# Node-row gathers that fetch 125 rows instead of 128 in a graph and mixture-of-experts kernel

## Chip, cores and metric

The kernel runs on one core of one Trainium2 chip. The metric is the device time of one execution in microseconds (us), taken as the median of several runs. Engines are named as the profile names them: PE is TensorE, PEld its weight loads, DVE is VectorE, ACT is ScalarE, POOL is GpSimd, SP is SyncE.

## What is computed

Two blocks with residuals work on 3125 nodes of 256 features. The first sums messages over 53,125 edges, sorted by their target node, with one of eight weight matrices for each edge type. The second is a layer of 16 experts of which each node uses two.

```
def _L0_gnn_ref(node_repr, weight, bias, edge_index, edge_types):
    h_all = jnp.einsum('ni,roi->rno', node_repr, weight)
    src, dst = (edge_index[0], edge_index[1])
    msgs = h_all[edge_types, src]
    messages = jax.ops.segment_sum(msgs, dst, num_segments=node_repr.shape[0])
    return messages + bias
...
x = x + _L0_gnn_ref(_layernorm(x), L0_gnn_weight, L0_gnn_bias, edge_index, edge_type_8)
x = x + _L0_ffn_ref(_layernorm(x)[None], L0_ffn_gate_w, L0_ffn_gate_b, L0_ffn_w1, L0_ffn_w2, L0_ffn_w3)[0]
```

## The kernel before

**Tables.** The normalized nodes are written to the HBM table `x_tab` once, each node as 512 numbers of fp16 (a high and a low half, 1 KiB a row).

**Chunks and groups.** The edges are cut into 425 chunks of `CE` = 125 edges, 17 chunks (`TC`) for each of 25 turns. A turn belongs to one tile of 125 nodes. The 17 chunks of a turn form six groups g0 to g5 (`GROUPS`): five of three chunks and one, g5, of two.

**Gathers.** POOL runs `gather_turn` (line 481): for each group it waits until DVE has put the group's node numbers into `idx`, and then issues one indirect DMA per chunk at line 487. Chunk c lands in `got[:, c, :]` and counts up the semaphore `gathered[c]` by 16. `idx` has 128 rows, of which DVE fills the first 125; the last three stay at zero from a memset at line 756, so these rows fetch node 0. Every reader of `got` in this stage takes rows 0 to 124 (`got[0:CE, ...]` at line 1265). `got` has room for one turn: a group's gather for turn t+1 is issued after the group's sum of turn t is taken.

**Sums.** PE's `window` (line 1255) waits for the `gathered` semaphores of a group's chunks and multiplies each chunk with a matrix of zeros and ones (`hot`, made by DVE at line 891), four matmuls a chunk, into a PSUM bank of the group. DVE's `add_window` adds the bank to `store` at line 909 and at line 911 copies the same group's node numbers for the next turn to `idx`, which lets POOL go on.

**Order of a turn.** PE: groups g3, g4, g5; the transposes of the second norm; g0 of the next turn; the gate's logits; `messages` (line 1277, 48 matmuls of the finished tile with the weights); g1 and g2 of the next turn. DVE: `low_tile` (line 923), the adds of g3, g4, g5, g0, g1, `add_tile`, the add of g2. After the add of g2 ACT takes the finished tile (line 634), `low_tile` follows on DVE, and then PE's next `messages`. POOL gathers in the order of the adds: g3, g4, g5 and g0 of the turn after as one batch of 11 gathers, and then g1 and g2, six gathers.

**Other POOL gathers.** After the turns POOL gathers the experts' input rows (line 521) and their outputs (lines 557 and 568), all of 128 rows. Plain DMAs of 125-row tiles are issued in two pieces, of 112 and of 13 rows (`SPREAD`, lines 48, 386, 397, 428 and 460).

Of the kernel before, what the change touches and what calls it, by code (L numbers as in the profile page):

```python
# [48 lines left out]
CE = 125  # L49
# [41 lines left out]
def build(nc, x, src, dst, etype, w_rel, b_rel, gate_w, gate_b, w1, w2, w3, out):  # L91
    x_tab = nc.dram_tensor("x_tab", (NODES, 2 * DIM), F16, kind="Internal").ap()
# [4 lines left out]
    with ExitStack() as ctx:  # L97
        def sb(name, shape, dt=F32):
            return ctx.enter_context(nc.sbuf_tensor(name, shape, dt))

        def sem(name):
            return ctx.enter_context(nc.semaphore(name))
# [62 lines left out]
        idx = sb("idx", [P, TC], I32)  # L165
        got = sb("got", [P, TC, 2 * DIM], F16)
# [118 lines left out]
        gathered = [sem(f"gathered{c}") for c in range(TC)]  # L285
# [180 lines left out]
        def _(pool):  # L466
# [14 lines left out]
            def gather_turn(n):  # L481
                for g, (c0, c1) in enumerate(GROUPS):

                    pool.wait_ge(idx_ready, n * NG + g + 1)
                    pool.sem_inc(gathers_begun, 1)
                    for c in range(c0, c1):
                        nc.gpsimd.indirect_dma_start(  # L487
                            got[:, c, :], None, x_tab,
                            bass.IndirectOffsetOnAxis(ap=idx[:, c:c + 1], axis=0)).then_inc(gathered[c], 16)

            for n in range(X_LOADS):
                pool.wait_ge(rows_stored[n], 2 * 16)
            gather_turn(0)
            pool.wait_ge(counts_ready, 5)
            visits = pool.value_load(n_visits[0:1, 0:1], min_val=TILES, max_val=TILES * TILES * GEN_W)
            with pool.Fori(1, visits) as n:
                gather_turn(n)
# [961 lines left out]
```

## Time and profile before

| | before |
|---|---|
| median of 3 runs | 1295.97 us (1294.93 to 1298.34) |
| profiled execution, its own time | 1299.05 us |
| span of the profiled execution, first to last instruction | 1297.4 us |
| mean granted TensorE clock | 0.795 |
| POOL busy | 667.5 us, 51% |
| DMA packets | 93629, 145.98 MB |

The span is what the rows below are measured in; 1.65 us of the profiled execution lie outside it. A row of a timeline gives the start in us from the span's start, the duration, engine, line and operation, output and inputs, a count where neighbours were merged, and in brackets the engine's idle time before it with what ended it.

### The profile page before, as it was taken

To read this page: it belongs to the slowest core of one execution; us is meant where nothing else is said; L and a number is where in the kernel's file an instruction comes from. 1 tells how busy PE (TensorE), PEld (TensorE's weight loads), DVE (VectorE), ACT (ScalarE), POOL (GpSimd) and SP (SyncE) were. 2 spreads that over 40 slices of the span, in tenths; PEclk is the share of its full clock that TensorE was granted. 3 is DMA by queue.
4 is the path that set the end of the run, shared out by engine and by line. 5 is a ranking of instruction groups with operands and counts; after the bars stand their busy time and mean duration, and the time that the engine had idled before them with its cause. 6 is when DMAs were issued, how large, how long until landed. Compare 5 with 4: busy or idle time off the path is not lost.

```text
span 1297.4 us, 19196 instructions
## 1 busy us (share of the span) xinstructions
PE 833.0 (64%) x4904; PEld 682.4 (53%) x4905; DVE 610.2 (47%) x1597; ACT 347.2 (27%) x397; POOL 667.5 (51%) x621
## 2 busy tenths in 40 slices
PE   1265667676666776667766667337897988897600
PEld 1144455555555554455555556326786876786500
DVE  6654455445555544444544555764343433333432
ACT  5502222233322222222233333312232222222200
POOL 1365545555455555554555442056444577738373
PEclk9867777777777777777777778768998988898955
DMA  9433333333333222232222321316625365454244
GB/s 225 145 112 102 105 97 101 105 99 105 112 107 96 76 76 77 77 97 69 73 77 77 93 69 33 117 57 218 203 66 185 101 191 168 150 194 103 88 131 125
DMA packets 93629, 145.98 MB, mean 113 GB/s; under 512 B 13367, under 2 KB 67595, under 8 KB 93610
## 3 DMA queue, kind: packets, MB, share of 16 engines
q0 software_dynamic: 25968, 70.94, 19.5%
q1 hardware_dynamic: 50794, 59.48, 14.3%
q10 hardware_dynamic: 16848, 15.34, 3.7%
q8 instruction: 7, 0.11, 0.0%
q14 instruction: 12, 0.10, 0.0%
HBM read 109.90 MB, written 33.98 MB: 111 GB/s over the span
## 4 chain that ended last, share of the span: by engine, by line
PE 29%; issue 23%; DVE 17%; another core or an unknown queue 9%; DMA 6%; DVEq 6%; ACT 4%; POOL 4%; ACTq 1%; SPq 0%; POOLq 0%
PE ps L1277 10%; PE ps L1265 7%; PE ps L1399 6%; PE ps L1381 4%; DVE part L923 4%; DMA y_tab<-ffn 3%; DVE hot L891 3%; ACT part L634 2%; POOL x_sb L557 2%; DVE store L909 2%; DVEq L909 2%; DMA acc<-in_x 1%; POOL store L568 1%; PE ps L1407 1%
## 5 line engine op out<-in xcount | busy, mean ns | idle before, releaser
L487 POOL DMA_INDIRECT got<-x_tab,idx x425 | 403.1, 949 | 380.4 <-DVE idx L911 232.8
L1265 PE MATMUL ps<-hot,got 125*128 125x256 f16 x1700 | 287.8, 324 | 142.8 <-issue 118.6
L1265 PEld LDWEIGHTS ps<-hot,got 125*128 125x128 f16 x1700 | 185.8, 114 | 237.7 <-issue 190.5
L909 DVE TENSOR_TENSOR store<-store,ps 128x512 f32 x150 | 102.9, 686 | 292.9 <-PE ps L1265 221.8
L1277 PE MATMUL ps<-part 128*128 128x256 f32 x1152 | 190.8, 341 | 25.0 <-DVE part L923 25.0
L1277 PEld LDWEIGHTS ps<-part 128*128 128x128 f32 x1152 | 186.0, 251 | 27.6 <-DVE part L923 27.6
L1399 PE MATMUL ps<-part,operands 128*128 x696 | 181.8, 411 | 1.8 <-DVE operands L1156 1.8
L1399 PEld LDWEIGHTS ps<-part,operands 128*128 128x128 f32 x696 | 132.3, 197 | 28.8 <-issue 2.7
L923 DVE SCALAR_TENSOR_TENSOR part<-store,part 128x256 fp32r<-128x256 f32 x192 | 102.9, 613 | 66.6 <-issue 40.6
L619 ACT ACTIVATE dev<-mv,eps 125x1 f32<-125x1 f32 x25 | 7.4, 295 | 469.0 <-DVE mv L938 451.3
L1381 PE MATMUL ps<-part,operands 128*128 x696 | 102.2, 298 | 39.9 <-DVE operands L1166 36.3
L891 DVE TENSOR_SCALAR hot<-key_row,pass,drel 125x256 f16<-125x256 f16 x425 | 123.7, 352 | 7.4 <-issue 7.0
L1381 PEld LDWEIGHTS ps<-part,operands 128*128 128x128 f32 x696 | 90.8, 199 | 43.9 <-issue 43.9
L634 ACT ACTIVATE part<-store 128x2048 fp32r x24 | 94.1, 3920 | 72.1 <-DVE store L909 72.1
L510 POOL TENSOR_TENSOR part<-store,part 128x2048 fp32r<-128x2048 f32 (+1 forms) x28 | 97.7, 3490 | 2.3
L508 POOL TENSOR_SCALAR part<-store 128x2048 fp32r<-128x2048 f32 (+1 forms) x28 | 41.4, 1479 | 103.8 <-PE ps L1399 86.9
L699 ACT CAST operands<-ps 128x512 fp32r<-128x512 f32 x58 | 34.0, 586 | 193.4 <-DVE ffn L1162 128.3
L1166 DVE TENSOR_TENSOR operands<-ps,operands 128x512 fp32r<-128x512 f32 x58 | 40.1, 692 | 85.4 <-ACT operands L699 82.7
L1298 PE MATMUL ps<-gw_sb,x2T 128*125 128x16 f32 x100 | 22.4, 341 | 81.4 <-ACT x2T L628 81.4
L521 POOL DMA_INDIRECT x_sb<-x_tab,oct_idx x64 | 61.0, 953 | 23.4 <-issue 17.1
L1298 PEld LDWEIGHTS ps<-gw_sb,x2T 128*125 128x125 f32 x100 | 19.8, 280 | 88.5 <-ACT x2T L628 88.5
L1162 DVE COPY ffn<-ps 128x256 f32<-128x256 f32 x58 | 24.6, 424 | 87.4 <-PE ps L1381 40.6
(198 smaller groups left out, 740.3 us busy)
## 6 DMA issues: line engine op xcount, KB each, us to landing
store<-in_L_ffn_w SPq DMA_DIRECT2D x48, 512.0 KB
xs_tab<-x_sb SPq DMA_DIRECT2D x16, 512.0 KB
y_tab<-ffn SPq DMA_DIRECT2D x9, 896.0 KB
ffn<-xs_tab ACTq DMA_DIRECT2D x59, 128.0 KB
y_tab<-ffn ACTq DMA_DIRECT2D x58, 128.0 KB
got<-x_tab,idx POOLq DMA_INDIRECT x425
acc<-in_x SPq DMA_DIRECT2D x5, 560.0 KB
x_tab<-got SPq DMA_DIRECT2D x5, 560.0 KB
```

The lines of the kernel that those rows point to most:

```text
L487: nc.gpsimd.indirect_dma_start(got[:, c, :], None, x_tab, bass.IndirectOffsetOnAxis(ap=idx[:, c:c + 1], axis=0)).then_inc(gathered[c], 16)
L510: nc.gpsimd.tensor_tensor(part[:, 2 * k + 1, at:at + cols], whole, high.bitcast(F32), ALU.subtract).then_inc(done, 1)
L521: nc.gpsimd.indirect_dma_start(xg[:, u, :], None, x2_tab, bass.IndirectOffsetOnAxis(ap=oct_idx[:, u:u + 1], axis=0)).then_inc(oct_got[u // ...
L634: nc.scalar.activation(high, buffer(v, 0, P * RELS).rearrange("p k (n r) -> p k r n", r=RELS), ACT.Copy, scale=1.0 / SCALE).then_inc(tile_ ...
L891: v.tensor_scalar(hot[0:CE, g % HOT, c - GROUPS[g][0], :], key_row[0:CE, :], pass0[0:CE, 0:1], drel[0:CE, bass.ds(turn * TC + c, 1)], ALU. ...
L909: v.tensor_tensor(window, window, ps[:, WIN_BANK[g], :].rearrange("p (k n) -> p k n", k=KT), ALU.add).then_inc(win_added, 1)
L923: last = v.scalar_tensor_tensor(out=low[:, k, rels, :], in0=whole_sums[:, rels, :], scalar=1.0 / SCALE, in1=high[:, k, rels, :].bitcast(F3 ...
L1265: last = mm(ps[:, WIN_BANK[g], k * KEYS:(k + 1) * KEYS], got[0:CE, c, a * DIM + k * P:a * DIM + (k + 1) * P], hot[0:CE, g % HOT, c - c0, : ...
L1277: last = mm(ps[:, bank, 0:DIM], (high, low)[a][:, k, r, :], wT[:, b, k, r * DIM:(r + 1) * DIM], start=(r == 0 and k == 0 and a + b == 0), ...
L1298: last = mm(ps[0:TP, GATE_BANK, 0:EXPERTS], x2T[:, k, :], gw_sb[:, k, :], start=(k == 0), stop=(k == KT - 1))
L1381: last = mm(ps[:, Y_BANK, 0:DIM], hidT[:, a, k, :], part3[:, bass.ds(at + b, 1), k, :].rearrange("p a n -> p (a n)"), start=(k == 0 and a ...
L1399: last = mm(ps[:, UP_BANK + w, :], xsT[:, a, k, :], part12[:, bass.ds(at + b, 1), w, k, :].rearrange("p a n -> p (a n)"), start=(k == 0 an ...
```

## The change

The gathers at line 487 name rows 0 to 124 of their destination and of the list of node numbers, instead of all 128. The number of gathers, their order, their semaphores and all their readers stay as they are.

```
     for c in range(c0, c1):
         nc.gpsimd.indirect_dma_start(
-            got[:, c, :], None, x_tab,
-            bass.IndirectOffsetOnAxis(ap=idx[:, c:c + 1], axis=0)).then_inc(gathered[c], 16)
+            got[0:CE, c, :], None, x_tab,
+            bass.IndirectOffsetOnAxis(ap=idx[0:CE, c:c + 1], axis=0)).then_inc(gathered[c], 16)
```

## Rows read from the trace of the kernel before

**Rows 1.** The page: span, busy time of each engine, DMA queue of POOL's gathers.

```profile
span 1297.4 us, 19196 instructions
...
PE 833.0 (64%) x4904; PEld 682.4 (53%) x4905; DVE 610.2 (47%) x1597; ACT 347.2 (27%) x397; POOL 667.5 (51%) x621
...
q0 software_dynamic: 25968, 70.94, 19.5%
```

**Rows 2.** The page: chain that ended last, by engine.

```profile
PE 29%; issue 23%; DVE 17%; another core or an unknown queue 9%; DMA 6%; DVEq 6%; ACT 4%; POOL 4%; ACTq 1%; SPq 0%; POOLq 0%
```

**Rows 3.** The page, groups by line: busy, mean ns of one, idle before.

```profile
L487 POOL DMA_INDIRECT got<-x_tab,idx x425 | 403.1, 949 | 380.4 <-DVE idx L911 232.8 <-issue 147.3 <-DVE n_wins L869 0.3
...
L909 DVE TENSOR_TENSOR store<-store,ps 128x512 f32 x150 | 102.9, 686 | 292.9 <-PE ps L1265 221.8
```

**Rows 4.** Timeline of one turn, all engines, from one add of g3 to the next.

```profile
507.04 0.68 DVE L909 TENSOR_TENSOR store<-store,ps 128x512 f32 x1
507.18 7.38 PE L1277 MATMUL ps<-part 128*128 128x256 f32 x48 [0.76 <-DVE part L923]
...
508.60 0.94 POOL L487 DMA_INDIRECT got<-x_tab,idx  x1 [4.99 <-DVE idx L911]
...
521.07 0.94 POOL L487 DMA_INDIRECT got<-x_tab,idx  x1 [0.30 <-issue]
...
524.86 0.69 DVE L909 TENSOR_TENSOR store<-store,ps 128x512 f32 x1 [11.70 <-PE ps L1265]
...
526.41 0.94 POOL L487 DMA_INDIRECT got<-x_tab,idx  x1 [4.40 <-DVE idx L911]
...
527.78 0.69 DVE L909 TENSOR_TENSOR store<-store,ps 128x512 f32 x1 [0.39 <-issue]
...
528.72 3.92 ACT L634 ACTIVATE part<-store 128x2048 fp32r x1 [0.99 <-DVE store L909]
...
530.41 1.47 PE L1265 MATMUL ps<-hot,got 125*128 125x256 f16 x12 [0.56 <-DVE hot L891]
...
532.84 4.29 DVE L923 SCALAR_TENSOR_TENSOR part<-store,part 128x256 fp32r<-128x256 f32 x8 [2.72 <-issue]
...
537.04 0.69 DVE L909 TENSOR_TENSOR store<-store,ps 128x512 f32 x1
...
538.61 0.94 POOL L487 DMA_INDIRECT got<-x_tab,idx  x1 [5.00 <-DVE idx L911]
```

**Rows 5.** Timeline of PE in the same turn, behind the messages.

```profile
514.41 1.56 PE L1265 MATMUL ps<-hot,got 125*128 125x256 f16 x11
516.42 0.27 PE L1265 MATMUL ps<-hot,got 125*128 125x256 f16 x1 [0.46 <-issue]
...
524.17 5.32 PE L1265 MATMUL ps<-hot,got 125*128 125x256 f16 x33 [0.34 <-issue]
```

**Rows 6.** Timeline of the turn before, the same three places.

```profile
477.22 8.53 PE L1277 MATMUL ps<-part 128*128 128x256 f32 x48 [1.16 <-DVE part L923]
...
491.13 0.95 POOL L487 DMA_INDIRECT got<-x_tab,idx  x1 [0.30 <-issue]
...
494.86 0.69 DVE L909 TENSOR_TENSOR store<-store,ps 128x512 f32 x1 [11.48 <-PE ps L1265]
```

**Rows 7.** Timeline of the last turn, whose batch has 8 gathers.

```profile
777.12 7.25 PE L1277 MATMUL ps<-part 128*128 128x256 f32 x48 [1.16 <-DVE part L923]
...
778.53 0.94 POOL L487 DMA_INDIRECT got<-x_tab,idx  x1 [5.01 <-DVE idx L911]
...
787.29 0.94 POOL L487 DMA_INDIRECT got<-x_tab,idx  x1 [0.30 <-issue]
...
790.60 0.69 DVE L909 TENSOR_TENSOR store<-store,ps 128x512 f32 x1 [7.49 <-remote]
```

**Rows 8.** Chain in order of time, second turn: a gather from issue to landing.

```profile
88.68 2.50 DMA got<-x_tab,idx
```

**Rows 9.** Line 487 alone: shortest, median and longest gather instruction.

```profile
L487 POOL DMA_INDIRECT got<-x_tab,idx x425: 940/946/1282, 48.5 to 787.3; - x142
```

## The prediction

> **What bounds the kernel now.** I read the page first, then the chain of waits, then one turn of the timeline. The page shows no engine full: PE is busy for 64% of the span and POOL for 51% [rows 1]. The chain that ended last has 23% "issue" and 9% "another core or an unknown queue" [rows 2], so a good part of it is waiting that busy times don't tell. The groups by line say where: the add at line 909 waits 221.8 us in total for PE's group sums, while the gathers of line 487, 949 ns each, wait 232.8 us for node numbers from DVE [rows 3]. POOL has room, and DVE waits for PE.
>
> The timeline of one turn shows the circle. From one add of g3 to the next 30.00 us pass (507.04 to 537.04) [rows 4]. In it: 1.56 us after the add of g3 POOL starts a batch of 11 gathers, one every 1.25 us ((521.07 - 508.60) / 10), whose last instruction ends at 522.01. At 524.86, 2.85 us after that end, DVE's add of g1 starts, after 11.70 us of idleness. Then the add of g2 (527.78), ACT's copy of the tile (528.72, 3.92 us), `low_tile` (532.84, 4.29 us) and the next add of g3 follow without slack: 12.18 us from the add of g1 to the add of g3. Sum: 1.56 + 13.41 + 2.85 + 12.18 = 30.00.
>
> What is not plain is why the add of g1 starts so late. PE's messages end at 514.56, and the matmuls of g1 are recorded right behind them, 11 of 12 from 514.41 on. But then PE slows down, with single matmuls and "issue" gaps, until 524.17, where 33 run in one stretch [rows 5]. Three turns tell what the end of that stretch hangs on. In the turn before, the messages took 8.53 us instead of 7.38, but the add of g1 came 17.64 us after their start (here 17.68), and 2.78 us after the batch's last gather instruction had ended (here 2.85) [rows 4, 6]. These two candidates move together. In the last turn they part: its batch has 8 gathers, three fewer, and the add of g1 comes 13.48 us after the messages' start, 4.2 us earlier, of which 3 x 1.25 = 3.75 us are the missing gathers; it is 2.37 us after the batch's end [rows 7]. So I read the batch of gathers, not PE's own work, as what the turn waits for: while gathers are in flight PE's group sums reach DVE late, and they come through about when the last gather has landed. A gather lands 2.50 us after its issue [rows 8], or 1.55 us after its instruction ends. What couples the two engines the trace doesn't say.
>
> **What the change does.** Bytes: a gather moves 125 KiB instead of 128 KiB, 2.3% less. 425 gathers save 1.3 MB of the queue's 70.94 MB [rows 1]; alone that is nothing, as no stage is bound by bytes.
>
> The DMA engines: the queue shows 25,968 packets for 70.94 MB [rows 1]. At 131,072 bytes a gather these are 541 gathers, so 48 packets each, three for each of 16 engines: shares of 8 rows. 125 rows cannot be dealt into 16 equal shares; 5 is the largest number up to 16 that gives equal ones, of 25 rows. Either fewer engines take equal shares, or 16 take unequal ones. Every gather in this trace has the packets of equal shares, and I take equal shares again: five engines. The packets of the queue took 19.5% of 16 engines' span, 0.195 x 16 x 1297.4 = 4048 engine-us, or 57.1 for each MB; a gather of 0.131 MB costs 7.48 engine-us, 0.47 us on each of 16 engines. With five engines it is 7.48 x 125/128 / 5 = 1.46 us on each. The landing is later by 0 (if unequal shares keep 16 engines) to 0.99 us. I take 0.8, near the upper end, as that end counts the wait of each packet in full, though the packets of one engine follow one another.
>
> The Trainium skill bears on this, page "DMA: Bandwidth & Descriptors", section "Why a DMA increments its semaphore by 16 and not by 1": the number of engines is the largest up to 16 that divides the slowest dimension, with the example that 100 partitions run on 10 engines; for 125 that would be 5. The same section names an exception, some direct copies from GpSimd that keep 16 engines with unequal shares; by it the landing term would be zero. No row here shows a gather of another size than 128.
>
> The POOL instruction: 940 to 1282 ns, median 946, whatever else goes on [rows 9]. The trace has no gather of other than 128 rows, so its price with 125 is bounded from both sides. If it follows the number of rows it falls by 0.949 x 3/128 = 0.022 us. If all of it follows the rows per engine it grows by 0.949 x (25/8 - 1) = 2.02 us. I take no change, the row that is there, and keep both ends.
>
> **Where it lies.** A later landing is not covered by the wait of PE for the rows themselves: the last gather of g0 is issued at 521.07 and lands by 523.6, and PE needs it at 530.41, 6.8 us later [rows 4, 8]. By that wait 0.8 us would be hidden, and this cover would be gone only beyond 6.8 us. But by the circle above the batch's end, landing included, is on the path of each turn. So each of the 24 turns after the first gets 0.8 us longer: 24 x 0.8 = 19 us. A longer instruction counts 11 times in a turn, as the batch has 11 gathers; the six of g1 and g2 lie beside ACT's copy and `low_tile`, with 5.00 us of POOL idleness behind them [rows 4]. No wait is added, and nothing moves past another queue.
>
> **Sum.** Span 1297.4 + 19.2 = 1316.6; the profiled execution has 1.65 us beside the span and ran 3.1 us over the median, so 1316.6 + 1.65 - 3.1 = 1315 us.
>
> **Rivals.**
> *No change: 1296 us.* Either the 16 engines stay, with unequal shares, or the circle is wrong and PE's slow stretch is its own matter, so that the 6.8 us of slack swallow the later landing. For it: the chain calls that stretch "issue", with no wait on a gather. Against it: the last turn [rows 7]. It decides if the landing moves by less than about 0.2 us (24 x 0.2 = 5 us).
> *Faster: 1290 us.* The instruction gets shorter with the rows, 0.022 us, and the landing stays: 11 x 0.022 x 24 = 5.9 us. For it: the batch is on the path. Against it: the instruction's time hardly varies, 940 to 946 ns from the shortest to the median [rows 9], as though it were made of fixed steps.
> *Much slower: POOL's instruction grows with the rows per engine.* Its place is line 487. At a quarter of the full growth, 0.50 us, a turn gets 11 x 0.50 + 0.8 = 6.3 us longer: 24 x 6.3 = 152, 1448 us. Beyond 5.00 / 6 = 0.83 us the idle time behind g1 and g2 is used up, and all 17 gathers count: at the full growth 17 x (1.25 + 2.02) + 4.4 = 60 us a turn, 24 x 30 = 720 us more, about 2015 us. A variant without a longer instruction: if the same five engines serve every gather, 1.46 us of work come every 1.25 us, the batch ends another 10 x 0.21 = 2.1 us later, and with the 0.99 the sum is 24 x 3.1 = 74 us, 1370 us. For it: nothing in the trace fixes what the 949 ns are made of. Against it: the change touches only the last three rows.
>
> **How the numbers follow.** Five engines at an unchanged instruction, 1315 us: 0.33. Much slower, 1370 us and up: 0.30. No change: 0.26. Faster: 0.11. A measurement of this kernel tells about 0.3% (3.9 us) from no change; so faster has 0.11, same 0.26, slower 0.63. The range starts at 1288 us, just under the faster case, and ends at 1450 us, at a quarter of the full growth; above it about 0.16 is left, below it 0.03. The likeliest case alone would lie between 1304 (a third of a us of later landing) and 1320 us.
>
> **What the profile after would show.** Right: line 487 still at 0.95 us and one gather every 1.25 us; the landing of a gather at about 3.3 us after its issue; queue q0 with 69.6 MB; the add of g1 about 3.6 us after the batch's last instruction has ended, and a turn of 30.8 us. Wrong: a turn of 30.0 us (landing hidden or 16 engines kept); an instruction of clearly more than 0.95 us, with POOL's idle time before g3 gone; or a turn that gets longer while the add of g1 no longer follows the batch's end, in which case the circle was misread.

## The result, and the profile after

| | before | after |
|---|---|---|
| median, run side by side | 1298.31 us (1294.93 to 1303.42) | 1202.34 us (1198.00 to 1204.08) |
| profiled execution, its own time | 1299.05 us | 1201.7 us |
| span of the profiled execution | 1297.4 us | 1200.0 us |
| mean granted TensorE clock | 0.795 | 0.807 |

The ratio is 0.926, with a 95% interval of 0.924 to 0.928. The change makes the kernel 7.4% faster. The forecast was 1315 us, in a range of 1288 to 1450.

The page of the kernel after, with span, busy times, the queue of POOL's gathers and the chain by engine; it answers to [rows 1, 2]:

```profile
span 1200.0 us, 19196 instructions
...
PE 787.3 (66%) x4904; PEld 660.5 (55%) x4905; DVE 619.4 (52%) x1597; ACT 349.2 (29%) x397; POOL 788.0 (66%) x621
...
q0 software_dynamic: 59968, 70.11, 24.1%
...
PE 27%; POOL 21%; issue 19%; DMA 12%; DVE 10%; ACT 4%; DVEq 2%; another core or an unknown queue 2%; ACTq 1%; POOLq 0%; SPq 0%
```

POOL is busy for 120 us more in a span that is 97 us shorter, and its share of the chain goes from 4% to 21%. "Another core or an unknown queue", on a single core a release that the profile couldn't place, falls from 9% to 2%.

The groups by line of the kernel after (busy time and mean of one, then the idle time before them); the first and the last answer to [rows 3]:

```profile
L487 POOL DMA_INDIRECT got<-x_tab,idx x425 | 523.2, 1231 | 173.1 <-issue 153.6 <-DVE idx L911 19.5
L1265 PE MATMUL ps<-hot,got 125*128 125x256 f16 x1700 | 279.6, 332 | 199.6 <-DMA got<-x_tab,idx 160.9 <-DVE hot L891 37.7 <-issue 0.6
...
L909 DVE TENSOR_TENSOR store<-store,ps 128x512 f32 x150 | 103.0, 687 | 190.9 <-PE ps L1265 142.8 <-issue 48.0
```

The PE line before the change, in the same view:

```profile
L1265 PE MATMUL ps<-hot,got 125*128 125x256 f16 x1700 | 287.8, 324 | 142.8 <-issue 118.6 <-DVE hot L891 16.8 <-DMA got<-x_tab,idx 6.1
```

Three things turned round. A gather instruction takes 1231 ns instead of 949. POOL waits 19.5 us for DVE's node numbers instead of 232.8. And PE's group sums, which lost 118.6 us to "issue" and 6.1 us to waiting for rows, now wait 160.9 us for rows and lose 0.6 us to "issue". Before, POOL waited for the circle; now the circle waits for POOL.

One turn of the kernel after, in the timeline (add of g0, messages, PE's sums of g1 and g2, three gathers, the adds of g1 and g2, ACT's copy, `low_tile`, the add of g3, the next messages); it answers to [rows 4, 5]:

```profile
450.54 0.69 DVE L909 TENSOR_TENSOR store<-store,ps 128x512 f32 x1 [0.78 <-issue]
450.61 7.20 PE L1277 MATMUL ps<-part 128*128 128x256 f32 x48
...
456.70 1.21 POOL L487 DMA_INDIRECT got<-x_tab,idx  x1 [0.30 <-issue]
...
457.65 2.79 PE L1265 MATMUL ps<-hot,got 125*128 125x256 f16 x24
458.21 1.21 POOL L487 DMA_INDIRECT got<-x_tab,idx  x1 [0.30 <-issue]
459.64 0.69 DVE L909 TENSOR_TENSOR store<-store,ps 128x512 f32 x1 [7.45 <-issue]
459.73 1.21 POOL L487 DMA_INDIRECT got<-x_tab,idx  x1 [0.30 <-issue]
...
462.65 0.69 DVE L909 TENSOR_TENSOR store<-store,ps 128x512 f32 x1 [0.38 <-PE ps L1265]
...
463.59 3.89 ACT L634 ACTIVATE part<-store 128x2048 fp32r x1 [0.99 <-DVE store L909]
...
467.68 4.29 DVE L923 SCALAR_TENSOR_TENSOR part<-store,part 128x256 fp32r<-128x256 f32 x8 [2.69 <-ACT part L634]
...
471.88 0.69 DVE L909 TENSOR_TENSOR store<-store,ps 128x512 f32 x1
...
476.85 6.18 PE L1277 MATMUL ps<-part 128*128 128x256 f32 x48
```

From one start of the messages to the next 26.24 us pass. POOL's 17 gathers at one every 1.515 us ((459.73 - 456.70) / 2) make 25.8 us, so POOL's pace all but sets the turn. Where the 3.8 us went is plain in one place. The messages end at 457.81, g1's sum follows without a gap, and the add of g1 starts at 459.64, 1.83 us behind the messages. Before, it started 10.30 us behind them (524.86 - 514.56). From there to the add of g3 12.24 us pass, against 12.18 before, so nothing moved in that stretch. What the turn gives back lies behind it: the next messages start 4.97 us after the add of g3 (476.85 - 471.88), where they started 0.14 us after it [rows 4], as PE waits for POOL's rows.

What stood there before was not PE's work. The twelfth matmul of g1 is recorded at 516.42 [rows 5], and DVE still waited until 524.86, 8.2 us after its end. The windows of the kernel before show PE over that stretch (busy time and count of PE, PEld, DVE, ACT and POOL, then the granted clock, the DMA share and GB/s):

```profile
516.00:518.00 2.00, 0.76 (x4) 0.31 (x4) 0.00 (x0) 0.00 (x0) 1.62 (x2) 1.00 0.35 92
518.00:520.00 2.00, 0.61 (x3) 0.19 (x2) 0.00 (x0) 0.00 (x0) 1.39 (x3) 1.00 0.33 105
520.00:522.00 2.00, 0.98 (x3) 0.21 (x2) 0.00 (x0) 0.00 (x0) 1.70 (x2) 0.64 0.44 127
522.00:524.00 2.00, 1.16 (x3) 0.23 (x3) 0.00 (x0) 0.00 (x0) 0.01 (x1) 0.50 0.26 70
```

In the first 4 us the granted clock is at its full 2.4 GHz, in the last 2 us at 1.2 GHz, and PE issues three or four matmuls in 2 us at either. The same stretch in PE's timeline:

```profile
518.54 0.27 PE L1265 MATMUL ps<-hot,got 125*128 125x256 f16 x1 [0.92 <-issue]
519.24 0.27 PE L1265 MATMUL ps<-hot,got 125*128 125x256 f16 x1 [0.43 <-issue]
...
522.04 0.39 PE L1265 MATMUL ps<-hot,got 125*128 125x256 f16 x1 [0.31 <-issue]
522.74 0.39 PE L1265 MATMUL ps<-hot,got 125*128 125x256 f16 x1 [0.31 <-issue]
```

The matmuls start 0.70 us apart at both clocks, so the clock is not what holds PE up. PE is held up, and its finished sums reach DVE late. After the change that hold-up is gone in every turn of this profile: the add of g1 comes 1.82 or 1.83 us behind the messages.

How much of the 97.4 us of span lies in the turns, the last add of g1 tells. Before, it started at 790.60 [rows 7]; after:

```profile
695.08 0.69 DVE L909 TENSOR_TENSOR store<-store,ps 128x512 f32 x1 [7.45 <-issue]
```

That is 95.5 us earlier, so all but 1.9 us of the gain lies in the turns. The last gather is no such mark: before, it started 3.3 us ahead of this add (787.29), and after, it starts 4.7 us behind it (699.74).

### The profile page after: what moved, and what is told of

Same layout as the page of the kernel before. It is cut to its first block, busy times and chain, and to the rows that moved or that the text cites. A ratio compares the mean times of both kernels' runs of the same rounds, so it can differ in the third digit from the quotient of the medians.

```text
span 1200.0 us, 19196 instructions
## 1 busy us (share of the span) xinstructions
PE 787.3 (66%) x4904; PEld 660.5 (55%) x4905; DVE 619.4 (52%) x1597; ACT 349.2 (29%) x397; POOL 788.0 (66%) x621
## 2 busy tenths in 40 slices
DMA packets 127629, 145.14 MB, mean 121 GB/s; under 512 B 46092, under 2 KB 102445, under 8 KB 127610
## 3 DMA queue, kind: packets, MB, share of 16 engines
q0 software_dynamic: 59968, 70.11, 24.1%
## 4 chain that ended last, share of the span: by engine, by line
PE 27%; POOL 21%; issue 19%; DMA 12%; DVE 10%; ACT 4%; DVEq 2%; another core or an unknown queue 2%; ACTq 1%; POOLq 0%; SPq 0%
POOL got L487 19%; PE ps L1399 8%; DMA got<-x_tab,idx 6%; PE ps L1277 6%; PE ps L1381 6%; PE ps L1265 4%; DMA y_tab<-ffn 3%; ACT part L634 2%; POOL x_sb L557 2%; PE ps L1407 1%; DMA acc<-in_x 1%; DVE part L923 1%; DVE store L909 1%; DMA x_tab<-got 1%
## 5 line engine op out<-in xcount | busy, mean ns | idle before, releaser
L487 POOL DMA_INDIRECT got<-x_tab,idx x425 | 523.2, 1231 | 173.1 <-issue 153.6
L1265 PE MATMUL ps<-hot,got 125*128 125x256 f16 x1700 | 279.6, 332 | 199.6 <-DMA got<-x_tab,idx 160.9
L1277 PE MATMUL ps<-part 128*128 128x256 f32 x1152 | 158.1, 301 | 0.0
L1277 PEld LDWEIGHTS ps<-part 128*128 128x128 f32 x1152 | 154.9, 210 | 0.1
L891 DVE TENSOR_SCALAR hot<-key_row,pass,drel 125x256 f16<-125x256 f16 x425 | 128.6, 398 | 8.8 <-issue 6.0
L1176 DVE TENSOR_TENSOR ffn<-ffn,ps 128x512 f32<-128x512 f32 x58 | 39.7, 685 | 54.9 <-PE ps L1399 33.5
L641 ACT COPY store<-store x25 | 56.2, 2246 | 0.0
```

The costliest lines, as they stand in the source:

```text
L487: nc.gpsimd.indirect_dma_start(got[0:CE, c, :], None, x_tab, bass.IndirectOffsetOnAxis(ap=idx[0:CE, c:c + 1], axis=0)).then_inc(gathered[c ...
L641: nc.scalar.copy(buffer(v + 1, 0, BK - TK), buffer(v, TK, BK)).then_inc(moved_on, 1)
L891: v.tensor_scalar(hot[0:CE, g % HOT, c - GROUPS[g][0], :], key_row[0:CE, :], pass0[0:CE, 0:1], drel[0:CE, bass.ds(turn * TC + c, 1)], ALU. ...
L1265: last = mm(ps[:, WIN_BANK[g], k * KEYS:(k + 1) * KEYS], got[0:CE, c, a * DIM + k * P:a * DIM + (k + 1) * P], hot[0:CE, g % HOT, c - c0, : ...
L1277: last = mm(ps[:, bank, 0:DIM], (high, low)[a][:, k, r, :], wT[:, b, k, r * DIM:(r + 1) * DIM], start=(r == 0 and k == 0 and a + b == 0), ...
```

## The experiments

125 rows change several things at once: the engines that share a gather, the three unused rows that all fetch node 0, the instruction's time, and so the pace. Three theories on what frees PE: **A**, a gather that takes all 16 engines holds PE up and one on five doesn't; **B**, the pace of the gathers, one every 1.25 us against 1.52; **C**, the rows of node 0. All kernels have the kernel before as their base, and each ratio is to that kernel on the same chip. "Pace" is the time from one gather's start to the next inside a train, read from POOL's timeline.

**126 rows, 14 engines.**

```
- got[:, c, :], ... idx[:, c:c + 1]
+ got[0:126, c, :], ... idx[0:126, c:c + 1]
```

> Gathers of 126 rows: 125 used ones and one unused row that asks for node 0; 126 is 14 x 9, so 14 engines with 9 rows each instead of 5 with 25. Theory A (all 16 engines taken by every gather is what holds PE up): the instruction stays near 0.95 us and gathers come every 1.25 to 1.3 us, and two engines stay free, so the add of g1 comes 1.8 us behind the messages as after the change; the turn is then no longer set by POOL at 17 x 1.28 = 21.8 us but by what is next, and the run takes 1080 to 1190 us. A softer form of A (any gather that takes most of the engines does it): like before the change, 1290 to 1300 us. Theory B (the pace: gathers every 1.52 us leave PE alone, every 1.25 us don't): 1290 to 1300 us. Theory C (the three unused rows of 128, which all fetch node 0, do it): one such row left, so somewhere between, 1200 to 1300 us.

Measured: 1304.4 us, ratio 1.001 (0.999 to 1.002). The instruction takes 1.00 us (median) and the pace is 1.31 us, so the batch of 11 is 0.6 us longer than before; nothing else changed. The strict form of A and C's "in between" are gone.

**Three other unused rows.**

```
- v.memset(idx[:, :], 0)
+ v.tensor_copy(idx[:, :], token_i[:, 2 * TILES:].to_broadcast([P, TC]))   # row p asks for node p
```

> Gathers of 128 rows as before the change, but the three unused rows ask for nodes 125, 126 and 127 instead of three times node 0. Theory C (same address three times in a gather): the stall is gone, the add of g1 comes about 1.8 us behind the messages; POOL's pace of 1.25 us then gives 1080 to 1190 us. Theories A and B: no change, 1290 to 1300 us, the add 9 to 10 us behind the messages.

Measured: 1302.2 us, ratio 1.000 (0.998 to 1.002). C falls.

**112 rows, 16 engines, none unused.** The turns after the first use `got[0:112]` and `idx[0:112]` at line 487.

> Gathers of 112 rows from the second turn on (rows 112 to 124 keep what the first turn fetched, so this kernel leaves a tenth of the edges' values out from then on); 112 is 16 x 7, so all 16 engines with 7 rows each, and no row is unused. Theory A: stalled as before, the add of g1 9 to 10 us behind the messages, 1280 to 1300 us. Theory B: gathers every 1.25 us or a little less, so the same, 1280 to 1300 us. Theory C (unused rows of node 0): stall gone, 1080 to 1190 us. Instruction: near 0.95 us if engines set it, about 0.83 us if rows do (0.949 x 112 / 128).

Measured: 1301.9 us, ratio 0.998 (0.996 to 0.9995), pace 1.24 us. C falls again, A and B stand.

**128 rows with a pause behind each.**

```
  nc.gpsimd.indirect_dma_start(got[:, c, :], ...)
+ nc.gpsimd.memset(pace[:, :], 0.0).then_inc(paced, 1)      # pace: 128 x 128 f32
+ pool.wait_ge(paced, n * TC + c + 1)
+ pool.sem_inc(pace_seen, 1)
```

> Gathers of 128 rows as before the change, but behind each POOL clears 128 numbers per partition and waits for that, about 0.2 to 0.4 us, so that a gather begins every 1.5 to 1.65 us instead of 1.25. Theory B (pace): PE's stall is gone, the add of g1 comes about 1.8 us behind the messages, and the run takes 17 x 1.5 to 1.65 us a turn, 1190 to 1270 us. Theory A (the gather's 16 engines) and C (rows of node 0): the batch of 11 gathers takes 3 to 4.4 us longer and the add still comes behind its last landing, so 1298 + 24 x 3 to 4.4 = 1370 to 1405 us.

Measured: 1425.4 us, ratio 1.094 (1.091 to 1.097). The pause is longer than meant, a gather every 1.95 to 2.1 us, and 17 of them alone make 34 us. So the time says nothing on A or B, but the groups by line do:

```profile
L1270 PE MATMUL ps<-hot,got 125*128 125x256 f16 x1700 | 325.2, 366 | 377.4 <-DMA got<-x_tab,idx 356.3 <-DVE hot L896 21.0
```

With 16 engines and 128 rows PE waits for rows and no longer for "issue". The add of g1, too, is back at 1.82 us behind the messages (they end at 521.76, it starts at 523.58). That speaks against A.

**128 rows with short pauses.** Each gather has a memset of its own slice behind it, and only the first gather of a group waits for the memsets before it.

```
+ pool.wait_ge(paced, n * TC + c0)                          # once per group
  nc.gpsimd.indirect_dma_start(got[:, c, :], ...)
+ nc.gpsimd.memset(pace[:, c, :], 0).then_inc(paced, 1)     # 8 x f16, or 120 bytes, per partition
```

> Gathers of 128 rows, and behind each a POOL memset of 8 numbers per partition, which nothing waits for within a turn: about 0.1 us, so a gather begins every 1.35 to 1.40 us instead of 1.25 (92 to 95 rows a us). Theory A (a gather on 14 or 16 engines holds PE up): the add of g1 stays 9 to 10 us behind the messages, 1300 to 1340 us. Theory B in the form that the first four runs leave (a pace that PE bears lies between 82 rows a us, after the change, and 91, the 112 rows): still stalled, so also 1300 to 1340 us; a threshold at another point than thought would show as a time of 23 to 24 us a turn, 1130 to 1170 us.

> Gathers of 128 rows with a POOL memset of 120 bytes per partition behind each, about 0.2 us: a gather every 1.46 to 1.55 us (83 to 88 rows a us), as after the change, but each on 16 engines. Theory B (pace): the stall is gone or nearly so, the add of g1 1.8 to 4 us behind the messages, 1190 to 1240 us. Theory A (engines): the batch of 11 takes 2.3 to 3.3 us longer and the add still comes behind its last landing, 1355 to 1380 us.

Measured: 1201.0 us with the small memset, ratio 0.927 (0.924 to 0.930), and 1226.6 us with the larger, 0.945 (0.942 to 0.949). POOL's timeline with the small one:

```profile
499.30 0.95 POOL L491 DMA_INDIRECT got<-x_tab,idx  x1 [0.79 <-POOL pace L494]
...
500.56 0.95 POOL L491 DMA_INDIRECT got<-x_tab,idx  x1 [0.18 <-issue]
...
501.81 0.95 POOL L491 DMA_INDIRECT got<-x_tab,idx  x1 [0.18 <-issue]
...
503.67 0.95 POOL L491 DMA_INDIRECT got<-x_tab,idx  x1 [0.79 <-POOL pace L494]
```

The memset hides in the gap that each gather has behind it, so three gathers still come 1.25 us apart; then the wait makes it 1.86 us. The mean is (503.67 - 499.30) / 3 = 1.46 us. On 16 engines and with all 128 rows this gives the time of the change, so A, which had 1300 to 1340 us here, falls. PE is not as free as after the change, though: the add of g1 comes 1.8 to 7.7 us behind the messages, from turn to turn. That the two times are so near is in part chance. My number for this run had been 1300 to 1340 us, since I had not seen that the wait would weigh more than the memset.

**85 rows on five engines, 64 rows on 16.** As for 112 rows, with 85 and 64.

> Gathers of 85 rows from the second turn on (rows 85 to 124 keep what the first turn fetched; a third of the edges' values is left out from then on): 5 engines with 17 rows each. By the instructions seen so far (933, 949, 1001 and 1231 ns for 7, 8, 9 and 25 rows an engine) some 1.08 us, a gather every 1.39 us, 61 rows a us. Theory A: five engines, no stall; POOL's pace gives 17 x 1.39 = 23.7 us a turn, 1130 to 1160 us. Theory B by gathers a us: 1.39 is close to 1.32, where the 126 rows stalled, so the stall may be back, 1290 to 1310 us; B by rows a us (61 is below 82): no stall, 1130 to 1160 us.

> Gathers of 64 rows from the second turn on (rows 64 to 124 keep what the first turn fetched; half of the edges' values is left out from then on): all 16 engines with 4 rows each. The instruction about 0.89 us, a gather every 1.19 us, 54 rows a us. Theory A (every gather on 16 engines): stalled, 1280 to 1300 us. Theory B by gathers a us: stalled, 1280 to 1300 us. Theory B by rows or bytes a us (54 is far below 82): no stall, and POOL's pace of 20.2 us a turn is no longer the limit either, 1060 to 1130 us.

Measured: 1247.2 us for 85 rows, ratio 0.962 (0.959 to 0.966), pace 1.41 us, in between; 1288.8 us for 64 rows, ratio 0.993 (0.991 to 0.995), pace 1.21 us, held up as before. Its last add of g1 starts at 790.03, as before the change (790.60); what it saves lies behind the turns, where it ran fewer instructions (18,976 in all instead of 19,196). Half the bytes don't free PE. So it is gathers per microsecond that count, not rows or bytes. The rows of the 64-row kernel show how (first gather of a batch of 11 and the add of g1 behind it, then the same of the last turn, whose batch has 8):

```profile
478.37 0.91 POOL L487 DMA_INDIRECT got<-x_tab,idx  x1 [5.21 <-DVE idx L911]
...
494.58 0.69 DVE L909 TENSOR_TENSOR store<-store,ps 128x512 f32 x1 [11.64 <-remote]
...
777.98 0.91 POOL L487 DMA_INDIRECT got<-x_tab,idx  x1 [5.24 <-DVE idx L911]
...
790.03 0.69 DVE L909 TENSOR_TENSOR store<-store,ps 128x512 f32 x1 [7.47 <-remote]
```

From the first gather to the add 16.21 us pass with 11 gathers and 12.05 with 8. With 126 rows, at a pace of 1.31 us instead of 1.21:

```profile
478.66 1.00 POOL L487 DMA_INDIRECT got<-x_tab,idx  x1 [4.36 <-DVE idx L911]
...
495.04 0.69 DVE L909 TENSOR_TENSOR store<-store,ps 128x512 f32 x1 [11.87 <-remote]
...
780.78 1.00 POOL L487 DMA_INDIRECT got<-x_tab,idx  x1 [4.38 <-DVE idx L911]
...
792.96 0.69 DVE L909 TENSOR_TENSOR store<-store,ps 128x512 f32 x1 [7.67 <-PE ps L1265]
```

16.38 and 12.18 us. Before the change it was 16.26 and 12.07 [rows 4, 7]. Theory **D**, to be tested next: while gathers come faster, each takes up (16.3 - 12.1) / 3 = 1.4 us of something that PE's results must also pass, whatever its rows, its engines and the pace at which POOL issues it.

**Even paces of 128 rows.** Memsets behind each gather again, but the waits look back a whole turn, so that they hold nothing up. First two memsets, of 8, 40 or 60 bytes:

```
+ pool.wait_ge(paced, n * (2 * TC) - 2 * (TC - c1))         # once per group, memsets of the turn before
  nc.gpsimd.indirect_dma_start(got[:, c, :], ...)
+ for u in range(2):
+     nc.gpsimd.memset(pace[:, c, u, :], 0).then_inc(paced, 1)
```

> Gathers of 128 rows, behind each two POOL memsets of 8 bytes per partition (0.12 us each), and no wait that holds POOL up within a turn: a gather every 1.35 us all through the turn. Theory D, formed from the runs so far (in five kernels PE's updates come through 15.6 to 15.8 us after the start of a batch of 11 and 11.5 us after that of 8, whatever the rows, the engines or the pitch: so each gather takes up 1.40 us of something that PE's updates must also pass): 1.35 is under 1.40, a queue builds, PE is held up again, and the run takes 1240 to 1300 us. A rival, E (only an unbroken fast batch behind a pause does harm; an even pace is good at any pitch): 17 x 1.35 + 0.3 = 23.3 us a turn; 1200 us is 24 turns of 26.1 us and 574 us of other stages, so 574 + 24 x 23.3 = 1130 to 1140 us.

> As the run before, with memsets of 40 bytes: a gather every 1.40 to 1.42 us. Theory D: just at the 1.40 us that a gather takes up, so little or no queue; 17 x 1.41 + 0.3 = 24.3 us a turn, 574 + 24 x 24.3 = 1150 to 1170 us; it should beat both kernels. If 5 engines and 16 are alike, it may also be held up as the 85 rows were at 1.41 (1247 us). Theory E: 1150 to 1165 us.

> As the two runs before, with memsets of 60 bytes: a gather every 1.44 to 1.46 us. Theory D: clear of 1.40, no queue, PE's updates of the messages at once; 17 x 1.45 + 0.3 = 25.0 us a turn, 574 + 24 x 25.0 = 1165 to 1180 us. Theory A (engines), already unlikely: 1350 us or more.

Measured: 1302.4 us (ratio 1.004, 1.002 to 1.005), 1303.6 us (1.005, 1.003 to 1.007) and 1290.1 us (0.995, 0.992 to 0.997). The paces came out at 1.27, 1.32 and 1.36 us, less than meant, as part of the memsets hid in the gap. All lie under 1.41 and all are held up, as D says; E, an even pace is good at any speed, falls. At 1.27 and 1.32 us the first gather of a batch of 11 and the add of g1 are again 16.3 to 16.4 us apart. PE's single matmuls tell the same: at 1.32 us four of their steps take 490.82 - 487.96 = 2.86 us, 0.715 us each, against 0.70 before the change at 1.25. Two steps make D's 1.4 us; why two, no run tells.

**The semaphore's increments.** `then_inc(gathered[c], 32)` at line 487, and PE waits for multiples of 32.

> As the kernel before the change, but each gather adds 32 to its semaphore instead of 16, and PE waits for 32s. Theory D with the semaphore's increments as what takes the 1.40 us: PE's updates come through about 31 us after the start of a batch of 11, and the run is far over 1400 us. Theory D with something else of the gather: the batch again 15.6 to 15.8 us, unless POOL's instruction itself grows, and 1290 to 1310 us.

Measured, in a single execution: 1296.8 us, and 494.19 - 477.89 = 16.30 us from the first gather of a batch to the add of g1. The value that is added is not what takes the time.

**Even paces above the border.** One memset of 230, 280, 300 or 340 bytes into six slices used in turn, the waits two groups back:

```
+ if g > 1 or not isinstance(n, int):
+     pool.wait_ge(paced, n * TC + (GROUPS[g - 2][1] if g > 1 else GROUPS[g - 2][1] - TC))
  nc.gpsimd.indirect_dma_start(got[:, c, :], ...)
+ nc.gpsimd.memset(pace[:, g % 2 * 3 + c - c0, :], 0).then_inc(paced, 1)
```

> Gathers of 128 rows on 16 engines, behind each one POOL memset of 230 bytes per partition, with no wait that holds POOL up. One memset of 120 bytes gave a gather every 1.325 us and 0.9 ns a byte came out of the runs before, so a gather every 1.42 to 1.43 us. Theory D (each gather takes up 1.41 us of what PE's updates must pass): just above, no lasting queue, though any hold-up takes long to drain; the turn is 17 x 1.425 + 0.3 = 24.5 us at best, 574 + 24 x 24.5 = 1162 us; with some hold-up 1160 to 1200 us. Theory E (only a pause between gathers helps, not an even pace): as the even paces so far, 1290 to 1305 us.

> The same with 280 bytes: a gather every 1.46 to 1.48 us. Theory D: clear of 1.41, the add of g1 1.8 us behind the messages; 17 x 1.47 + 0.3 = 25.3 us a turn, 574 + 24 x 25.3 = 1181 us, 1170 to 1190 us, which beats both kernels. Theory E: 1290 us or more.

> The same with 340 bytes: a gather every 1.52 us, the pace of the 125 rows, but 128 rows on 16 engines. Theory D: all that the change does is its pace, so the time after the change, 1202 us, within 10 us. If the rows or the engines do part of it, the time stands away from that.

> Gathers of 128 rows with one POOL memset of 300 bytes per partition behind each: a gather every 1.47 to 1.48 us. Theory D: above the border POOL's pace alone sets the turn, 17 x 1.475 + 0.3 = 25.4 us, 574 + 24 x 25.4 = 1183 us, between 1180 and 1192 us. If PE is still held up enough at this pace to delay POOL, as at 1.42 us a gather (1222 us), more than 1192 us.

> The changed kernel beside it on the same chip: 1198 to 1204 us, so 10 to 20 us above the run before this one.

Measured, with the changed kernel run beside the pace of 1.474 us:

| pace | memset | time | ratio to before, interval | POOL's wait for node numbers, in total |
|---|---|---|---|---|
| 1.416 us | 230 bytes | 1222.5 us | 0.943 (0.940 to 0.946) | 50.1 us |
| 1.456 us | 280 bytes | 1186.0 us | 0.915 (0.911 to 0.918) | 1.9 us |
| 1.474 us | 300 bytes | 1217.2 us | 0.933 (0.930 to 0.936) | 20.7 us |
| 1.508 us | 340 bytes | 1199.1 us | 0.923 (0.921 to 0.926) | 1.3 us |
| 1.515 us | none, 125 rows | 1206.0 us | 0.925 (0.922 to 0.927) | 11.3 us |

The row of 1.508 us settles the main question. It has 128 rows on 16 engines, and shares nothing with the change but the pace; their ratios, 0.923 and 0.926, have intervals that overlap. That the memsets themselves free PE is ruled out by the even paces of 1.27 and 1.32 us, which had two behind each gather and no gain. POOL's timeline of the kernel at 1.508 us, two gathers:

```profile
503.64 0.95 POOL L491 DMA_INDIRECT got<-x_tab,idx  x1 [0.16 <-issue]
...
505.15 0.95 POOL L491 DMA_INDIRECT got<-x_tab,idx  x1 [0.16 <-POOL pace L494]
```

PE's timeline, the messages and the sums of g1 and g2:

```profile
500.97 6.91 PE L1282 MATMUL ps<-part 128*128 128x256 f32 x48
507.72 2.79 PE L1270 MATMUL ps<-hot,got 125*128 125x256 f16 x24
```

DVE's timeline, the add of g1:

```profile
509.71 0.69 DVE L914 TENSOR_TENSOR store<-store,ps 128x512 f32 x1 [7.20 <-issue]
```

The messages end at 507.88 and the add starts 1.83 us later, to the hundredth as after the change, and in all 23 turns it is 1.82 or 1.83 us.

D's border is less sharp than I had it. Two of the numbers above missed: 1222.5 where 1160 to 1200 was expected, 1217.2 where 1180 to 1192 was. In both POOL still waits for DVE, as the last column says. A third number missed as well: the changed kernel was expected 10 to 20 us above the pace of 1.474 us and came 11 us below it. The groups by line of the kernel with 280 bytes:

```profile
L491 POOL DMA_INDIRECT got<-x_tab,idx x425 | 413.9, 974 | 112.1 <-issue 100.7 <-POOL pace L494 9.4 <-DVE idx L916 1.9
...
L914 DVE TENSOR_TENSOR store<-store,ps 128x512 f32 x150 | 102.3, 682 | 169.7 <-PE ps L1270 141.0 <-remote 22.0 <-issue 6.7
```

The same of the kernel with 300 bytes:

```profile
L491 POOL DMA_INDIRECT got<-x_tab,idx x425 | 413.0, 972 | 133.8 <-issue 106.9 <-DVE idx L916 20.7 <-POOL pace L494 6.2
...
L914 DVE TENSOR_TENSOR store<-store,ps 128x512 f32 x150 | 102.6, 684 | 205.6 <-PE ps L1270 170.8 <-remote 27.7 <-issue 7.1
```

In both PE is still held up somewhat (in the turn at 513.83 to 522.19 of the 280-byte kernel the add of g1 comes 5.0 us behind the messages, at 527.21), but in the first the delay never reaches POOL, and in the second it does. Between 1.41 and about 1.48 us a hold-up that once arises would by D drain slowly, as each gather leaves only a few hundredths of a microsecond; why the pace of 1.456 us escapes and that of 1.474 doesn't, no run tells. Nor is it shown that pace alone settles the time there: 85 rows on five engines at 1.41 us came to 0.962 (0.959 to 0.966), 128 rows on 16 engines at 1.416 us to 0.943. At 1.508 us the hold-up is gone. With 125 rows at 1.515 us it can still come: in the second profile of the changed kernel (the last row of the table) the add of g1 comes 2.2 to 4.8 us behind the messages in 7 of 23 turns.

**Pace in the batch alone.** The 280-byte memset behind the gathers of g3, g4, g5 and g0 only (`if g not in (1, 2)`).

> Memsets of 280 bytes behind the 11 gathers of g3, g4, g5 and g0 alone; those of g1 and g2 every 1.25 us. POOL's sum is 11 x 1.47 + 6 x 1.25 = 23.7 us a turn. Theory D: six gathers at 1.25 leave 6 x 0.16 = 1.0 us of queue, which the eleven drain at 0.06 us each, 0.66 us; so small hold-ups, the turn 24 to 26 us, 1150 to 1200 us. If the hold-up feeds itself, as the 85 rows at 1.408 us did (28.4 us a turn), 1240 us or more.

Measured: 1223.6 us, ratio 0.942 (0.939 to 0.946), over the 1150 to 1200 us expected. The six gathers at 1.25 us bring the hold-up back; POOL waits 64.7 us for DVE.

The best kernel is the one with the 280-byte memset: 1186.0 us, 0.915 (0.911 to 0.918), below the changed kernel's 0.926 (0.924 to 0.928). It keeps all 128 rows. The paces next to it on either side, 1.416 and 1.474 us, gave slower kernels, so its margin is thin.

## Why the prediction was wrong

**Held.** Five engines with 25 rows each. The packets bear it out: the page counts 13,367 of them under 512 bytes before and 46,092 after, 77 more for each of the 425 gathers, which is 7 for each of 11 engines without rows. With 126 rows it counts 15,917, or 6 more a gather, 3 for each of two such engines. The instruction's time bears it out too, which follows the rows per engine and not the rows. Line 487 alone, shortest, median and longest. With 64 rows, 4 an engine:

```profile
L487 POOL DMA_INDIRECT got<-x_tab,idx x425: 902/908/1377, 48.3 to 786.5; - x142
```

With 112 rows, 7 an engine:

```profile
L487 POOL DMA_INDIRECT got<-x_tab,idx x425: 927/933/1382, 48.5 to 787.1; - x142
```

With 126 rows, 9 an engine:

```profile
L487 POOL DMA_INDIRECT got<-x_tab,idx x425: 997/1001/1306, 48.8 to 789.9; - x142
```

With 85 rows, 17 an engine:

```profile
L487 POOL DMA_INDIRECT got<-x_tab,idx x425: 1100/1104/1510, 48.1 to 740.0; - x142
```

85 rows take longer than 128 (1104 against 946 ns [rows 9]), and 8 more rows an engine bring it to the 1214 ns of 125 rows. The Trainium skill, page "DMA: Bandwidth & Descriptors", section "Why a DMA increments its semaphore by 16 and not by 1", gives as the number of engines the largest up to 16 that divides the slowest dimension. With the rows as that dimension it makes 16, 16, 14, 5 and 5 for 64, 112, 126, 85 and 125. The medians stand in the order of the rows per engine that this makes, so the traces agree. The rival with 16 engines and unequal shares falls with it: at 8 rows an engine or fewer 125 rows would have stayed near 946 ns.

**Mis-sized: the POOL instruction.** I took no change, with the ends -0.022 and +2.02 us. It grew by 1.214 - 0.946 = 0.268 us, as "much slower" had it in kind, at about 14 ns for each further row of an engine between 17 and 25 rows, (1214 - 1104) / 8. By my circle that would have cost 24 x 11 x 0.268 = 71 us.

**Mis-sized, and without effect: the landing.** I took 0.8 us more. The chain in order of time has 14 gathers of these turns from issue to landing, at 4.16 to 6.34 us, against 2.50 us [rows 8]; two of them:

```profile
365.08 6.34 DMA got<-x_tab,idx
...
468.90 4.60 DMA got<-x_tab,idx
```

So some 1.7 to 3.8 us more. The kernel at 1.508 us a gather has the same time with 16 engines, so the later landing costs nothing that the time shows; POOL, which waits for DVE for only 19.5 us in all, is what the turn waits for.

**The step that failed: the circle.** "I read the batch of gathers [...] as what the turn waits for" was right as far as it went: gathers in flight do delay PE's sums, and [rows 7] showed it. Wrong was to price it by POOL's pace and the landing, so that anything that makes the batch longer makes the turn longer one for one. The runs show a fixed 1.4 us for each gather instead: from 1.21 to 1.32 us of pace the add of g1 comes 16.2 to 16.4 us after the start of a batch of 11 in the turns read, and about 12.1 us after that of 8. Below that price a slower POOL therefore cost nothing, and a pace above it removes the hold-up and gains 8.5 us at the add of g1, of which POOL's own pace takes back 4.7: 30.0 us a turn became 26.2. The clue stood in my own text: the last turn was 4.2 us earlier for three gathers fewer, and I put 3.75 us down to 3 x 1.25 and let the other 0.45 go. 4.2 / 3 = 1.40 was the price.

**The rivals.** As a sign of a wrong forecast the text had "a turn that gets longer while the add of g1 no longer follows the batch's end, in which case the circle was misread". The add no longer follows the batch, but the turn got shorter. Another of its signs came true, an instruction of clearly more than 0.95 us with POOL's idle time before g3 gone (it is 0.30 us now), but it stood for a slower kernel. "Faster" was priced at 1290 us with a shorter instruction; the gain came from a longer one, so that rival had the direction by luck. "Much slower" had the growth right and the effect wrong. Its case at a quarter of the full growth comes to 24 x 6.3 = 151 us, not 152, and nothing hangs on it. None had the possibility that slower gathers free PE. **Bytes:** 70.11 MB instead of the 69.6 forecast; the packets rose from 25,968 to 59,968, 80 more a gather, which may carry the difference.

## What to carry to other kernels

When an engine that looks held up has "issue" or an unplaced release as its reason, look for another engine that issues a train of indirect DMAs beside it, and compare turns with trains of different length: the difference per DMA is the price of one, and it need not be the pace at which they are issued. Where trains are issued faster than that price, try slowing them down before trying to make them smaller; a memset of the right length was enough here, and the best pace must be found by measurement, as just above the price the time is fickle. A gain that comes with a change of shape may be a gain of pace: put the pace back with the old shape before crediting the shape.

## What the runs showed of the hardware that was not expected

- While POOL's gathers follow each other every 1.21 to 1.32 us, PE issues a matmul only now and then (three or four in 2 us, 0.70 us from one start to the next, at a granted clock of 1.00 and of 0.50 alike), and its finished sums reach DVE up to 8 us after their end. DVE is not slowed: its 12.2 us from the add of g1 to the add of g3 are the same in both kernels. The price is 1.4 us a gather with 64, 112, 126 and 128 rows, on 14 and on 16 engines, and with increments of 16 or 32. What POOL's gathers and PE share there, no run shows.
- The time of POOL's gather instruction grows with the rows per engine: 908, 933, 946, 1001, 1104 and 1214 ns for 4, 7, 8, 9, 17 and 25. The largest step for one row, 55 ns, lies where 16 engines become 14.
- A gather on fewer than 16 engines has more small packets: 77, 6 and 55 more under 512 bytes for 125, 126 and 85 rows, which is 7, 3 and 5 for each engine without rows. With 112 rows, on 16 engines, there are none beyond those of the first turn, which fetches 125.
- POOL leaves 0.30 us between two gathers, and a memset fits into it: one of 8 numbers per partition, 0.12 us, left the pace at 1.25 us.
